# Value products of two key tiles in one block, gate logits by long products, one activation table

### Which function is being tuned?

```python
q = einsum('bnsd,neod->bneso', sx, wq); k = einsum('bnsd,nod->bnso', sx, wk); v = einsum('bnsd,nod->bnso', sx, wv)
scores = einsum('bnesd,bntd->bnest', q, k) * d ** 0.5 + causal
att = softmax(scores, axis=-1)
qkv = einsum('bnest,bntd->bnesd', att, v)
qkv = where(pad[:, :, None], 0.0, qkv)
out = transpose(qkv, (0, 1, 3, 2, 4)).reshape(b, nh, s, ne * d)
gs = softmax(einsum('bnsf,nef->bnse', out, gate_w) + gate_b[None, :, None, :], axis=-1)
mixed = einsum('bnsed,bnse->bnsd', out.reshape(b, nh, s, ne, d), gs)
...
node = h @ W1            # (N, 16)
hw = einsum('nc,kcf->nkf', h, W2); x = einsum('nk,nkf->nf', node, hw); x = adj @ x
```

### Which lines change?

In every odd tile t the value products of tiles t-3 and t-2 are issued one behind the other; even tiles have none. The sums follow them, four tiles late where it was three. The outputs of a unit are copied one tile later. The gate logits are made with the weights stationary and 512 rows moving, copied to SBUF and turned by transposes; the mask of block 0 has its own buffer and is made earlier; its weighing is a tile later. One activation table is loaded at the start of the attention. In the stage behind, the node factors are transposed from the rows already there, and some products are placed otherwise.

```diff
--- before.py
+++ after.py
@@ -350,7 +350,7 @@
 class Plan:
 
 
-    LAG, LEAD, QBUFS, PAIRED = 3, 4.0, 4, 3
+    LAG, LEAD, QBUFS, PAIRED = 4, 4.0, 4, 3
     BLOCKS = (0, 0, 0, 0, 1, 1, 1, 1, 2, 2, 2, 3, 3, 3, 3, 4, 4, 4, 4, 5, 6, 5, 6, 5, 6, 5, 6, 2)
 
     def __init__(self):
@@ -506,12 +506,13 @@
         self.spare = [at("hid", 2, 2560, one), at("y", 3, 2048, one), at("fsq", 3, 2560, one)]
         small = lambda name, shape: ctx.enter_context(nc.sbuf_tensor(f"x_{name}", shape, F32))
         self.gate = small("gate", [P, QT * NH, NE])
+        self.gateT = small("gateT", [NH * NE, BLK])
         self.gtop, self.gsum = small("gtop", [P, QT * NH]), small("gsum", [P, QT * NH])
         self.o_landed = [sem(f"o_landed{i}") for i in range(2)]
-        (self.kept_ready, self.masked, self.gates_summed, self.gate_asked, self.gate_exp, self.gate_ready, self.shares_ready,
+        (self.gates_copied, self.gates_turned, self.kept_ready, self.masked, self.gates_summed, self.gate_asked, self.gate_exp, self.gate_ready, self.shares_ready,
          self.gate_spread, self.weighed_ready, self.halves_added, self.centred, self.sq_ready, self.var_ready, self.log_ready,
          self.scale_ready, self.normed_ready, self.fx_ready, self.nz_ready, self.links) = (sem(x) for x in (
-            "kept_ready", "masked", "gates_summed", "gate_asked", "gate_exp", "gate_ready", "shares_ready", "gate_spread",
+            "gates_copied", "gates_turned", "kept_ready", "masked", "gates_summed", "gate_asked", "gate_exp", "gate_ready", "shares_ready", "gate_spread",
             "weighed_ready", "halves_added", "centred", "sq_ready", "var_ready", "log_ready", "scale_ready", "normed_ready",
             "fx_ready", "nz_ready", "links"))
 
@@ -524,15 +525,15 @@
                          self.o_scratch[b, :, n, 0:nt * P].rearrange("(e d) s -> d e s", d=HD)).then_inc(self.o_landed[b % 2], 16)
 
 
-    def mask(self, pool, held, b, nt, on):
+    def mask(self, pool, held, b, nt, on, kept):
         cols = slice(0, nt * P)
         held(self.o_landed[b % 2], 16 * NH * (b // 2 + 1))
         if b > 0:
             held(self.masked, b)
-        pool.tensor_scalar(self.kept[:, cols], self.sxT[:, b * BLK:b * BLK + nt * P], 0.0, 0.0, ALU.is_equal, ALU.is_equal)\
+        pool.tensor_scalar(kept[:, cols], self.sxT[:, b * BLK:b * BLK + nt * P], 0.0, 0.0, ALU.is_equal, ALU.is_equal)\
             .then_inc(self.kept_ready, 1)
         held(self.kept_ready, b + 1)
-        pool.tensor_tensor(on[:, :, cols], on[:, :, cols], self.kept[:, cols].unsqueeze(1).to_broadcast([P, NE, nt * P]),
+        pool.tensor_tensor(on[:, :, cols], on[:, :, cols], kept[:, cols].unsqueeze(1).to_broadcast([P, NE, nt * P]),
                            ALU.mult).then_inc(self.masked, 1)
 
     def share(self, pool, held, b, j):
@@ -560,6 +561,12 @@
             .then_inc(self.nz_ready, 1)
 
 
+    def copy_gates(self, act, held, b, nt, ps_gate):
+        held(self.gates_summed, b + 1)
+        if b > 0:
+            held(self.gates_turned, b)
+        act.copy(self.gateT[:, 0:nt * P], ps_gate[0:NH * NE, 0:nt * P]).then_inc(self.gates_copied, 1)
+
     def exponents(self, act, held, b, nt):
         held(self.gate_asked, b + 1)
         g = self.gate[:, 0:nt * NH, :]
@@ -595,7 +602,7 @@
         groups = nt * NH
         g, shape = self.gate[:, 0:groups, :], [P, groups, NE]
         gb = self.w["gate_b"].rearrange("p (n e) -> p n e", e=NE).unsqueeze(1).to_broadcast([P, nt, NH, NE])
-        held(self.gates_summed, b + 1)
+        held(self.gates_turned, b + 1)
         if b > 0:
             held(self.shares_ready, QT * b)
         link(dve.tensor_tensor(g.rearrange("p (t n) e -> p t n e", n=NH),
@@ -630,12 +637,17 @@
         held(self.masked, b + 1)
         if b > 0:
             held(self.weighed_ready, QT * b)
+        for e in range(NE):
+            last = pe.matmul(ps_gate[0:NH * NE, 0:nt * P], self.w["gate_w"][:, e * NH * NE:(e + 1) * NH * NE], on[:, e, 0:nt * P],
+                             start=(e == 0), stop=(e == NE - 1))
+        last.then_inc(self.gates_summed, 1)
+
+    def turn_gates(self, pe, held, b, nt, ps_gate):
+        held(self.gates_copied, b + 1)
         for j in range(nt):
-            to = ps_gate[:, j * NH * NE:(j + 1) * NH * NE]
-            for e in range(NE):
-                last = pe.matmul(to, on[:, e, j * P:(j + 1) * P], self.w["gate_w"][:, e * NH * NE:(e + 1) * NH * NE],
-                                 start=(e == 0), stop=(e == NE - 1))
-        last.then_inc(self.gates_summed, 1)
+            last = pe.transpose(ps_gate[:, j * NH * NE:(j + 1) * NH * NE], self.gateT[:, j * P:(j + 1) * P],
+                                self.w["ident"][0:NH * NE, 0:NH * NE])
+        last.then_inc(self.gates_turned, 1)
 
     def spread(self, pe, held, b, j, ps_gate):
         held(self.shares_ready, QT * b + j + 1)
@@ -730,6 +742,7 @@
 
         END = plan.first[UNITS - 1]
         on = nc.alloc_sbuf_tensor_at("a_first_o_in", [P, NE, BLK], F32, offset=first_q_at)
+        kept = nc.alloc_sbuf_tensor_at("a_first_kept", [P, BLK], F32, offset=first_q_at + 4 * NE * BLK)
         ps_gate, ps_cen, ps_var = ps_slot
 
         def scores_of(t):
@@ -827,13 +840,14 @@
 
             held(pack_landed, 16)
             held(post_landed, 16)
+            held(scores_ready, plan.score_end[plan.last(UNITS - QBUFS + 1)])
+            mixer.mask(pool, held, 0, QT, on, kept)
             held(scores_ready, plan.score_end[END - 1])
-            mixer.mask(pool, held, 0, QT, on)
             for j in range(QT):
                 mixer.share(pool, held, 0, j)
             for j in (0, 2):
                 mixer.add_half(pool, held, 0, j)
-            mixer.mask(pool, held, 1, QT, mixer.o_in[1])
+            mixer.mask(pool, held, 1, QT, mixer.o_in[1], mixer.kept)
             mixer.not_zero(pool, held, 0, QT, None)
 
         @block.scalar
@@ -890,13 +904,14 @@
                 act.copy(l_tile[:, 0:width], ps_l[:, 0:width]).then_inc(l_copied, 1)
 
             held(pack_landed, 16)
+            act.preload_act_table_set("natural_log_exp_and_others")
             for u in range(QBUFS):
                 queries(u)
             high_shift(0)
             for t, (parts, extra) in enumerate(plan.steps):
                 u = tiles[t][0]
                 exponents(t)
-                if u > 0 and t == plan.first[u]:
+                if u > 0 and t == plan.first[u] + 1:
                     copy_outputs(u - 1)
                 for v in range(u):
                     if t == plan.last(v) + LAG + 1:
@@ -906,6 +921,8 @@
                         queries(which)
                     if kind == "turn":
                         high_shift(which)
+                if t == END:
+                    mixer.copy_gates(act, held, 0, QT, ps_gate)
                 if t == END + 1:
                     mixer.exponents(act, held, 0, QT)
                 if t == END + 8:
@@ -1022,7 +1039,7 @@
                     mixer.tops(dve, held, link, 0, QT, ps_gate)
                     mixer.totals(dve, held, link, 0, QT)
                 for j in range(QT):
-                    if t == END + 3 + j:
+                    if t == END + 4 + j:
                         mixer.weigh(dve, held, 0, j, ps_gate, on)
             add(TILES - 1)
             mixer.norm(dve, held, 0, QT, ps_cen)
@@ -1133,7 +1150,9 @@
                         for g in part:
                             for_max(g)
                     if first_half and t > 0:
-                        outputs(t - 1)
+                        if t % 2 == 1 and t > 2:
+                            outputs(t - 3)
+                            outputs(t - 2)
                         if t - LAG in sums_done:
                             sums(sums_done.index(t - LAG))
                 for kind, which in extra:
@@ -1145,15 +1164,18 @@
                     held(post_landed, 16)
                     held(slot_free, len(plan.slots))
                     mixer.gate_products(pe, held, 0, QT, ps_gate, on)
+                if t == END + 1:
+                    mixer.turn_gates(pe, held, 0, QT, ps_gate)
                 for j in range(QT):
-                    if t == END + 2 + j:
+                    if t == END + 3 + j:
                         mixer.spread(pe, held, 0, j, ps_gate)
-                if t == END + 6:
+                if t == END + 2:
                     mixer.centre_sx(pe, held, 0, QT, ps_cen)
-                if t == END + 7:
+                if t == END + 8:
                     mixer.centre(pe, held, 0, QT, ps_cen)
                 if t == END + 9:
                     mixer.variances(pe, held, 0, QT, ps_var)
+            outputs(TILES - 2)
             outputs(TILES - 1)
             for k, done in enumerate(sums_done):
                 if done + LAG >= TILES:
@@ -1231,7 +1253,7 @@
             held(pack_landed, 16)
             for mix, ffn, zsum, ahead in steps():
                 if ahead:
-                    mixer.mask(pool, held, *ahead, on[ahead[0] % 2])
```

(20 more changed lines are left out.)

### What did one profiled run look like?

The page is one execution under the profiler, slowest core; times in us unless marked ns, Lnnn a source line. Parts: engine busy times, 40 slices in busy tenths (PEclk is TensorE's granted clock), DMA queues, the critical chain, the costliest instruction groups (busy, mean ns, idle before and its releaser), DMA issues. The chain is left out here.

```text
span 2343.9 us, 29154 instructions
## 1 busy us (share of the span) xinstructions
PE 2172.6 (93%) x10838; PEld 1083.2 (46%) x10838; DVE 1330.2 (57%) x2463; ACT 1043.2 (45%) x2035; POOL 1244.7 (53%) x481
## 2 busy tenths in 40 slices
PE   7998769999999999999999999999878998999998
PEld 3545334444444444444444445444434543455555
DVE  4222458777777777777767767655334555122232
ACT  0222225555555566666556656565443445111111
POOL 2000015668688889888898988876434654000000
PEclk9999579999999999999999999999877899899998
DMA  7662211110100000000000000000033000434320
GB/s 279 224 222 77 80 33 50 34 34 23 34 19 19 20 19 15 6 13 19 12 15 15 1 19 11 19 4 24 19 115 95 19 10 1 174 126 165 133 66 7
DMA packets 44811, 133.06 MB, mean 57 GB/s; under 512 B 8312, under 2 KB 21784, under 8 KB 38232
## 3 DMA queue, kind: packets, MB, share of 16 engines
q1 hardware_dynamic: 44296, 130.80, 16.9%
q10 hardware_dynamic: 384, 0.52, 0.1%
HBM read 101.87 MB, written 8.98 MB: 47 GB/s over the span
## 5 line engine op out<-in xcount | busy, mean ns | idle before, releaser
L946 DVE TENSOR_REDUCE a_tops<-ap_slot 128x1 f32<-128x512 f32 (+3 forms) x1428 | 891.3, 672 | 373.7 <-PE ap_slot L1064 264.2
L875 ACT ACTIVATE a_probs<-ap_score 128x512 f32<-128x512 f32 x1404 | 775.4, 596 | 626.9 <-PE ap_score L1084 578.4
L1064 PE MATMUL ap_slot<-kst,a_qst 96*128 96x512 f32 (+3 forms) x1568 | 601.7, 408 | 52.1 <-DVE a_tops L946 25.8
L1084 PE MATMUL ap_score<-a_qst,kst 98*128 98x512 f32 x1404 | 628.6, 455 | 8.5 <-DMA a_qst<-shift_scratch 5.1
L820 POOL TENSOR_TENSOR a_pair_sum<-a_probs 128x2048 f32<-128x2048 f32 (+3 forms) x139 | 464.5, 3342 | 255.5 <-ACT a_probs L875 254.0
L825 POOL TENSOR_TENSOR a_pair_sum<-a_pair_sum,a_probs 128x2048 f32<-128x2048 f32 (+1 forms) x142 | 571.6, 4025 | 38.3 <-ACT a_probs L875 19.3
L1084 PEld LDWEIGHTS ap_score<-a_qst,kst 98*128 98x128 f32 x1404 | 268.3, 193 | 359.9 <-issue 315.4
L1098 PE MATMUL ap_o<-a_probs,vals 128*32 128x512 f32 (+3 forms) x3520 | 403.8, 531 | 7.1 <-ACT a_probs L875 6.3
L1064 PEld LDWEIGHTS ap_slot<-kst,a_qst 96*128 96x128 f32 x1568 | 303.7, 198 | 140.3 <-DVE a_tops L946 81.2
L1828 PE MATMUL mp_near<-moe_adj,z 128*128 128x512 f32 (+1 forms) x364 | 172.5, 592 | 0.0
L269 PE MATMUL gp_near<-g_adj,xn 128*128 128x512 f32 (+1 forms) x364 | 157.2, 586 | 16.1 <-DVE xn L170 16.1
(11 more groups left out here) (203 smaller groups left out, 1681.6 us busy)
## 6 DMA issues: line engine op xcount, KB each, us to landing
g_adj<-adj_main SPq DMA_DIRECT2D x12, 1792.0 KB, 6.8
moe_adj<-adj_main SPq DMA_DIRECT2D x12, 1792.0 KB, 6.8
g_adj<-adj_main SPq DMA_DIRECT2D x12, 1536.0 KB, 6.2
moe_adj<-adj_main SPq DMA_DIRECT2D x12, 1536.0 KB, 6.5
a_qst<-a_q_high SPq DMA_DIRECT2D x184, 64.0 KB, 2.0
a_qst<-a_q_low SPq DMA_DIRECT2D x96, 64.0 KB, 2.0
o_scratch<-a_o_tile SPq DMA_DIRECT2D x24, 256.0 KB, 2.4
x_o_in<-o_scratch SPq DMA_DIRECT2D x20, 256.0 KB, 5.5
```

The costliest lines, as they stand in the source:

```text
L875: act.activation(probs[t % PROBS][:, :, j * P:(j + 1) * P], ps_score[k % 3][:].rearrange("p (e s) -> p e s", e=NE), ACT.Exp).then_inc(prob ...
L946: dve.tensor_reduce(to, at, X, ALU.max).then_inc(slot_free, 1)
L1064: last = pe.matmul(to[:, i * keys:(i + 1) * keys], qst[u % QBUFS][0:3 * HD, e + i, j * P:(j + 1) * P], kst[0:3 * HD, n, (b if diagonal els ...
L1084: last = pe.matmul(to, kst[0:ROWS, n, key_tile * P:(key_tile + 1) * P], qst[u % QBUFS][0:ROWS, :, j * P:(j + 1) * P], start=True, stop=Tru ...
```

### How long did it take before?

| | |
|---|---|
| time, median of 3 | 2350.72 us (2350.45 to 2350.92) |
| profiled execution | 2345.84 us, span 2343.9 us |
| busy in the span: PE, DVE, ACT, POOL | 93%, 57%, 45%, 53% |
| 340 to 1240 us (attention, 512 rows): DVE, ACT, POOL busy per 100 us | 72 to 79, 48 to 61, 52 to 91 |
| 340 to 1240 us: PE busy per 100 us | 89 to 99 |
| 1240 to 1540 us (most tiles of the block of 256 rows): PE, POOL busy per 100 us | 94 to 99, 83 to 92 |
| 1640 to 1740 us (late, no more maxima): PE busy, granted clock | 77 of 100, 0.87 |
| PE waits for the reductions of the maxima (VectorE) | 25.8 us in 38 waits |
| PE waits for the sums of probabilities (GpSimd), for the probabilities (ScalarE) in value products | 12.1 us, 6.3 us |
| PE waits for the mask of block 0 (GpSimd) | 4.5 us, once |
| gate logits: 176 + 32 short product instructions | 29.3 + 7.0 us busy |

### Did it help?

New time over old: 1.010, so slower.

The kernel got slower: 2370.2 us (2365.55 to 2377.52, 4 runs) against 2350.6 us, ratio 1.010 with a 95% interval of 1.0057 to 1.0142. The profiled execution has a span of 2367.4 us, 23.5 us more than before.

| profiled execution | attention ends | stage behind it | rest | span |
|---|---|---|---|---|
| before | 1739.5 us | 256.9 us | 347.5 us | 2343.9 us |
| after | 1780.1 us | 245.7 us | 341.6 us | 2367.4 us |

The account below looks back on a forecast made before the run. TensorE was taken to set the attention's pace, with VectorE's reductions close behind. The terms summed to about -23 us, shaded to -16 for unseen VectorE stalls, giving 2335 us, range 2305 to 2364.

Parts of the forecast that it names:

- end-of-unit work on VectorE: In the attention: the inversions at each unit's end fall into bursts with less slack, +8 us.
- a merge saves 0.28 us: TensorE in the attention: fewer switches between wide and value products, about 219 merges, at most 61 us.
- VectorE's slower pace: Bursts of eight slots, three buffers: the eighth slot waits 0.3 to 0.45 us, eating the saving in full 512-row tiles.
- Its terms for the merge and its waits: Attention: full tiles +5 us, diagonal pairs -14, 256-row block -10, waits of later sums and value products -8.
- full tiles: Full 512-row tiles, about 115 pairs: slot waits eat the saving, within -0.05 and +0.15 us a pair, +5 us.
- diagonal ones: Diagonal pairs, about 52, have short bursts and keep 0.28 us each: -14 us.
- the 256-row block: About 50 pairs: VectorE has room but GpSimd is 83 to 92% busy, so perhaps -10 us is kept.
- the earlier mask: In the attention: making the mask earlier takes away most of its 4.5 us wait, -4 us.
- the gate logits and the table: Long products and transposes cost about what short ones did; one table saves ScalarE time only: 0.
- The strongest way to the other side: VectorE's stalls cost 0.3 us more per full pair than merging saves; with inversions near 2368 us; slower by over 0.2%: 0.24.
- the gains of 8 and 4 us for the waits: Later sums and value products remove about half of 12.1 + 6.3 us of waits, -8; earlier mask, -4.

### Why was the prediction wrong?

The prediction was 2335 us, between 2305 and 2364, with a gain as the likelier outcome; measured were 2370.2 us against 2350.6.

**The main cause: the multiply of the finished unit's outputs moved into the time of a GpSimd add.** The change delays the sums of probabilities from three tiles to four, and one constant places the whole chain behind them. So VectorE's multiply with two SBUF operands (128x512, once per unit) moved one tile later, and there it waits for a GpSimd add of 4.5 us that has already begun: its median went from 0.69 to 2.60 us. TensorE, with three slots of maxima between itself and VectorE, waited 2.4 to 4.0 us beside nineteen of the 28 multiplies where it had waited 1.3 or less, its waits for the maxima rose from 25.8 to 86.6 us, and behind each long wait it ran for some microseconds at the lower clock (mean 0.93 instead of 0.98 between 340 and 1240 us). With this chain alone put back one tile the kernel took 2319.35 us, 51 us less than 2370.2; with this chain alone delayed in the kernel before it took 2401.0 us, 55 us more than before's 2346.1; and with the multiply replaced in its late place by a reduction with one SBUF operand (the division left out) it took 2325.9 us, so 44 of the 51 us go with the multiply's blocking, and about 7, near the spread of the runs, with the late place as such.

**The step that failed.** The prediction gave the end-of-unit work on VectorE 8 us, because "The inversions at each unit's end fall into bursts with less slack". It thought of slack inside VectorE's own bursts and asked neither where the multiply would stand nor what GpSimd would be doing then. The term was 51 us by the two kernels' times, 46 us if each is taken against before in its own series. The place was to be read from the diff (the lag of the sums also times the copy, the inversions and the multiply), and the danger from the trace: in the kernel before one of the 28 multiplies already lasted 2.56 us, under a running add, and in seven units the next add began only 0.2 us behind the multiply's end.

**The merge of the value products: the trade was right, the sum too kind.** The prediction held that a merge saves 0.28 us, at most 61 us in all, and that VectorE's slower pace (0.60 to 0.65 us a slot against 0.47) eats it in 512-row tiles. The two blocks in a row took 1.86 us, close to the 1.89 read from before; slot products at the end of a burst were 0.60 us apart, and with the multiply in its good place their weight loads waited 171 us for VectorE with merged blocks against 80 with single ones. Its terms for the merge and its waits, without the 8 us for the inversions, came to 27 us of gain (+5, -14, -10, -8), or 19 with them. Measured, with the chain in its good place: 2319.35 us with merged blocks, 2320.5 without. In the profiled executions the first twenty units, all of 512 rows, lost 10 us, where the prediction had them gain 9 (+5 for full tiles, -14 for diagonal ones); the last eight, half of them of 256 rows, gained 16, where it had 10 for the 256-row block.

**The rest of the change: sized at 4 us, it was 26.** The prediction gave 4 us to the earlier mask and nothing to the gate logits and the table. With the merge undone and all else kept the kernel took 2320.5 us, 26 us under before. Its profiled execution was 20.0 us shorter: 8.5 us in the attention, 8.8 us in the stage behind and 2.7 us in the last stage, which the change doesn't touch. Two places in the attention show what the sum missed. First both before, then the first of them with the merge undone:

```profile
1674.81 0.73 PE L1084 MATMUL ap_score<-a_qst,kst 98*128 98x512 f32 x2
...
1680.06 6.98 PE L636 MATMUL ap_slot<-wp_post,a_first_o_in 128*128 128x16 f32 x32 [4.51 <-POOL a_first_o_in L535]
...
1686.88 0.77 PE L1084 MATMUL ap_score<-a_qst,kst 98*128 98x512 f32 x1
...
1723.07 1.28 ACT L583 ACT_TABLE_LOAD   x1
...
1725.53 0.80 PE L1084 MATMUL ap_score<-a_qst,kst 98*128 98x512 f32 x1 [2.93 <-ACT a_probs L875]
```

```profile
1678.77 0.73 PE L1101 MATMUL ap_score<-a_qst,kst 98*128 98x512 f32 x2
...
1679.43 3.61 PE L641 MATMUL ap_slot<-a_first_o_in,wp_post 128*16 128x512 f32 x8
...
1682.97 0.50 PE L1101 MATMUL ap_score<-a_qst,kst 98*128 98x512 f32 x1
```

TensorE had waited 4.51 us for the mask of block 0, then ran at the lower clock (granted 0.50 from 1679.5 to 1693.2 us) and spent 6.98 us on the 32 short gate products. With the earlier mask there is no wait, the clock stays at 1.00, and the long products take 3.61 us. From the last scores ahead of the gate to the first one behind it went by 12.07 us before and 4.20 us now. So the step that failed here is the mask's term: the prediction priced the wait alone, and not the clock behind it. Its view that long and short products cost about the same was closer: in later blocks, at a granted clock of 0.75 to 0.79, the 32 short ones took 4.5 to 4.7 us, and the long ones with their transposes take 4.0 at full clock. The table was put at nothing because it saves ScalarE time only; but two table loads in the last unit stood ahead of exponentials, and TensorE waited 2.9 us for the probabilities behind them (all such waits of scores: 3.4 us before, 0.7 with the merge undone). In the stage behind, the gate products keep TensorE busy for 23.0 us where it was 29.3, and the products for the node factors 2.8 us where it was 7.8; the prediction had no term for the latter. How the 26 us split was not tried with runs of their own.

**The strongest way to the other side** had nearly the right time, 2368 us, by luck. It made merged blocks lose 0.3 us more a pair than they save, and they lost nothing on the whole. Nor does its own working give 2368: with +34.5 us for 115 full pairs and the other terms as they stand the sum is +6.5 us, which is 2357 us; it comes near 2368 only without the gains of 8 and 4 us for the waits.

Put together, the differences between the kernels are -26 us for the rest, -1 for the merge and +51 for the late chain: +24 us. They add up so by construction (2370.2 - 2346.1) and are no check of each other; the +20 of the result is taken against before's 2350.6 us in the first series.

### What carries over to other kernels?

When a constant that sets a lag is changed, list everything that it times, and for each VectorE instruction with two SBUF operands look up what GpSimd runs at the new time: a 0.7 us instruction can come to last as long as GpSimd's. Here a single tile's shift of one multiply per unit was worth 51 us, more than the change to the matmuls around it. And before switches between kinds of products on a busy engine are saved by issuing in larger groups, compare the group with the buffers to the next engine: with three slots and a consumer at 0.6 us against a producer at 0.47, eight in a row gave back nearly all that the merge saved. And a wait of some microseconds on TensorE is to be priced with the clock behind it: 4.5 us of waiting for a mask came with 13.7 us at half the clock.

### What did the runs show of the hardware?

- A VectorE multiply of 128x512 with both inputs in SBUF, started during a GpSimd add, ended 0.55 us after the add, whatever it had waited (2.62 us long in the unit shown, 2.87 us at most in the kernel after; 0.57 and 0.67 us after it where it started in the last 0.12 us of the add); one of 128x256 ended 0.28 us after it, and lasted up to 4.21 us, 4.67 in the kernel before with the delayed chain. A reciprocal and reductions of the maxima in the same time kept their 0.94 and 0.62 us, and a reduction of 128x512 SBUF to SBUF kept 0.69 us in all 24 units of that width, 23 of them during such an add.
- Idle time on TensorE cost more than itself: behind 3.44 us of it the granted clock was 0.53 for 7.3 us. In the merged kernel 45 us more of waits for the maxima went with 58 us more of attention (early against late chain), and in the kernel before with the delayed chain 28 us more went with 55 us of added time.
- Waits that don't show among TensorE's products can be read from its weight loads: 91 us more there between the kernels with single and with merged blocks, while the product waits for the maxima rose by 16 us only (25.5 to 41.2).
